# Small attention matmuls that take two tokens at once, cut into pieces among the projections

## The edit

Groups are handled in pairs. A unit is half of each of the two groups: 64 token rows of one and 64 of the other. One score matmul multiplies the queries of two tokens, one of each group, by a key tile of 64 columns that holds the heads of both, with the other group's features zeroed; one value matmul takes the exponentials of two tokens by a value tile of 36 columns, in the same way zeroed. The zeroed tiles are made by ScalarE (KM, VM) with a scale of 0 or 1 per partition, and queries and keys are turned once for a pair (QT, KT), after its odd group. Scores and value products follow two steps behind the projections, not one. The scores of a unit are cut into four pieces between pieces of B1, and are then handled by one maximum, one subtraction and one exponential. After the last group, two units are finished in one step. Rows of x are loaded and stored by units; the buffers of the first two blocks and of the latent weights are laid out anew. The core of the diff:

```diff
--- before.py
+++ after.py
-    ATTN: ("B2", "BE", "B3"),
+    ATTN: ("VM", "B2", "BE", "B3", "L2", "LE", "L3", "LM"),
...
-QK_ATTN = (tuple(f"B1.{j}" for j in range(6)) + tuple(f"B2.{j}" for j in range(4))
-           + tuple(f"B1.{j}" for j in range(6, 12)) + tuple(f"B2.{j}" for j in range(4, 8)))
+QK_ATTN = ("B1.0", "B1.1", "B1.2", "B1.3", "B2.0", "B1.4", "B1.5", "B2.1", "B1.6", "B1.7", "B2.2",
+           "B1.8", "B1.9", "B2.3", "B1.10", "B1.11")
+LAST = {"L2": "B2", "LE": "BE", "L3": "B3", "LM": "VM"}
...
+           QK_ATTN + ("Y.2",) + fill(PV_TURN, (), ("CT",)),
+           parts("B2", 0, 4) + ("C1",) + parts("L2", 0, 4) + parts("B3", 0, 4) + ("WA", "EA")
+           + parts("L3", 0, 4)),
...
-    ATTN: (("B2", "C1", "BY", "WE"), ("B2", "WB", "CT", "BY", "CU", "WE"), ("B2", "BY", "WE"),
-           ("B2", "Y", "CT", "BY", "CU", "WE")),
+    ATTN: (("VM", "B2", "C1", "BY", "WE"), ("VM", "B2", "WB", "CT", "KM", "BY", "CU", "WE"),
+           ("VM", "B2", "BY", "WE"), ("VM", "B2", "Y", "CT", "KM", "BY", "CU", "WE"),
+           ("VM", "B2", "C1", "LM", "L2")),
...
-ATTN_DVE = ("B1q", "B2.0", "B1k", "B2.1", "BE", "B1t.0", "1", "B3.0", "B1t.1", "2", "B3.1",
-            "B3.2", "B1v", "B1w", "3", "WE")
+EVEN_ATTN_DVE = ("B1q", "B2", "B1k", "1", "BE", "2", "B3.0", "B3.1", "B1v", "B1w", "3", "WE")
+ODD_ATTN_DVE = ("B1q", "B2", "B1k", "QT", "1", "BE", "KT", "2", "B3.0", "B3.1", "B1v", "B1w", "3", "WE")
...
 DVE_ORDER = {
-    ATTN: (fill(ATTN_DVE, end=("WA", "EA")), fill(ATTN_DVE, ("EB",), ("CT",), ("CU", "EC")),
-           fill(ATTN_DVE), fill(ATTN_DVE, (), ("CT",), ("CU",))),
+    ATTN: (fill(EVEN_ATTN_DVE, end=("WA", "EA")), fill(ODD_ATTN_DVE, ("EB",), ("CT",), ("CU", "EC")),
+           fill(EVEN_ATTN_DVE), fill(ODD_ATTN_DVE, (), ("CT",), ("CU",)),
+           ("B2", "BE", "L2", "B3.0", "B3.1", "LE", "WA", "EA", "L3.0", "L3.1")),
...
-        if kind in want:
-            out.append((name, int(part) if part else None, phase, t - 1 if kind == "late" else t))
+        lag = 0 if kind != "late" else 1 if phase != ATTN or name in LAST else 2
+        if kind in want and t >= lag:
+            out.append((LAST.get(name, name), int(part) if part else None, phase, t - lag))
...
+def block_rows(k, c, n):
+    g = n % GROUPS
+    if n >= GROUPS:
+        return k.sources[c][g * P:(g + 1) * P, :]
+    pair = k.sources[c][g // 2 * 2 * P:(g // 2 + 1) * 2 * P, :]
+    return pair.rearrange("(g m r) n -> m g r n", g=2, m=2)[g % 2]
...
-    a.qz = sb("qz", [P, 2, H // 2, 2, HD])
+    a.e = sb("e", [P, UNIT, H])
+    a.eT = sb("eT", [P, UNIT, H])
+    a.qT = sb("qT", [P, S, H])
+    a.kT = sb("kT", [P, S, 2, H])
+    a.vTu = sb("vTu", [P, 4, S, HD])
+    a.vT = sb("vT", [P, 2, S // 2, 2, HV])
+    a.top = sb("top", [P, UNIT])
+    a.rs = sb("rs", [P, UNIT])
+    a.part = sb("part", [P, 4])
+    a.ctxt = sb("ctxt", [P, H, HD])
+    both = sb("v_ctxh", [P, S, HD])
+    a.v = a.ctxh = both
+    a.q = sb("q", [P, H, 2, HD])
     a.kd = sb("kd", [P, H, 2, HD])
-    mid = sb.at
...
+    v.tensor_reduce(a.part[:, 0:2], k.ident[:, :].rearrange("p (q g d) -> p g q d", q=GB, g=2),
+                    AX.XY, ALU.add).then_inc(k.vT_ones, 1)
+    v.tensor_reduce(a.part[:, 2:4], k.ident[:, :].rearrange("p (b a d) -> p a b d", b=2, a=2),
+                    AX.XY, ALU.add).then_inc(k.vT_ones, 1)
+    dve.wait_ge(k.vT_ones, 2)
+    for j in range(2):
+        v.memset(a.vT[:, :, :, j, HD + 1:], 0.0).then_inc(k.vT_ones, 1)
+        v.tensor_copy(a.vT[:, :, :, j, HD],
+                      a.part[:, 2 + j:3 + j].unsqueeze(2).broadcast_to([P, 2, S // 2])
+                      ).then_inc(k.vT_ones, 1)
+    dve.wait_ge(k.vT_ones, VT_ONES)
...
 def attention_tensor(pe, nc, k, a, slot, n, part):
-    g = n
     if slot == "B1":
         if part == 0:
-            if g == 0:
+            if n == 0:
                 pe.wait_ge(k.wqkv_low, 3)
             pe.wait_ge(k.yT_high, n + 1)
-            if g == 1:
-                pe.wait_ge(k.qkv_ready, 4)
-            if g >= 2:
-                pe.wait_ge(k.ctx_ready, 5 * (g - 2) + 4)
+            pe.wait_ge(k.q_ready, n)
+            pe.wait_ge(k.k_ready, n)
+            if n > ATTN_LAG:
+                pe.wait_ge(k.ctx_ready, 3 * (n - ATTN_LAG - 1) + 2)
         for i in (2 * part, 2 * part + 1):
             j, at = divmod(i, 3 * KC)
             wpart, xpart = SPLIT[at // KC]
@@ -969,7 +1004,9 @@
         if part == 0:
             pe.wait_ge(k.yTv_ready, 2 * KC * (n + 1))
-            pe.wait_ge(k.e_ready, 2 * g)
+            pe.wait_ge(k.v_ready, n)
+            if n >= ATTN_LAG:
+                pe.wait_ge(k.e_ready, n - ATTN_LAG + 1)
         for i in range(3 * part, 3 * part + 3):
             wpart, xpart = SPLIT[i // KC]
             mm = nc.tensor.matmul(k.pb[:, 0, :], a.yTv[:, xpart, n % 2, i % KC, :],
@@ -978,44 +1015,45 @@
             mm.then_inc(k.b1_done, 1)
     if slot == "B2":
+        p, m = divmod(n, 2)
         if part == 0:
-            pe.wait_ge(k.qkT_ready, 2 * g + 2)
-            pe.wait_ge(k.qkv_ready, 5 * g + 5)
-        m = part // 4
-        if part == 4:
-            pe.wait_ge(k.e_ready, 2 * g + 1)
-        for i in (2 * (part % 4), 2 * (part % 4) + 1):
+            pe.wait_ge(k.qT_ready, p + 1)
+            pe.wait_ge(k.keys_apart, 2 * p + 2)
+            pe.wait_ge(k.v_ready, min(n + ATTN_LAG, GROUPS))
+            pe.wait_ge(k.e_ready, n)
+        for i in (2 * part, 2 * part + 1):
             for b in range(2):
-                q = 2 * m + b
+                rows = slice((2 * m + b) * S, (2 * m + b + 1) * S)
                 for c in range(GB):
-                    rows = slice(q * S, (q + 1) * S)
                     mm = nc.tensor.matmul(
-                        k.pb[c * S:(c + 1) * S, b, m * D // 2 + i * H:m * D // 2 + (i + 1) * H],
-                        a.qT[rows, c * C8 + i, :], a.kT[rows, c * C8 + i, :],
+                        k.pb[c * S:(c + 1) * S, b, i * 2 * H:(i + 1) * 2 * H],
+                        a.qT[rows, c * C8 + i, :],
+                        a.kT[rows, c * C8 + i, :, :].rearrange("p g t -> p (g t)"),
                         start=True, stop=True)
-        if part % 4 == 3:
+        if part == 3:
             mm.then_inc(k.scores_done, 1)
     if slot == "B3":
         if part == 0:
-            pe.wait_ge(k.vT_ready, g + 1)
-            pe.wait_ge(k.vT_ones, 4)
-            pe.wait_ge(k.eT_ready, g + 1)
-            pe.wait_ge(k.qkv_ready, 5 * (g + 1) + 4 if g + 1 < GROUPS else 5 * GROUPS)
-        m = part // 2
-        if part == 2:
-            pe.wait_ge(k.ctx_ready, 5 * g + 2)
-        for i in range(4 * (part % 2), 4 * (part % 2) + 4):
-            for b in range(2):
-                c = 2 * m + b
-                for q in range(GB):
-                    rows = slice(c * S, (c + 1) * S)
-                    mm = nc.tensor.matmul(
-                        k.pb[q * S:(q + 1) * S, 2 + b,
-                             m * D // 2 + i * HV:m * D // 2 + (i + 1) * HV],
-                        a.eT[rows, q * C8 + i, :], a.vT[rows, g % 2, q * C8 + i, :],
-                        start=True, stop=True)
-        if part % 2 == 1:
+            pe.wait_ge(k.vT_ready, 2 * n + 2)
+            pe.wait_ge(k.vT_ones, VT_ONES)
+            pe.wait_ge(k.eT_ready, n + 1)
+            pe.wait_ge(k.q_ready, min(n + ATTN_LAG + 1, GROUPS))
+            pe.wait_ge(k.k_ready, min(n + ATTN_LAG + 1, GROUPS))
+            if n:
+                pe.wait_ge(k.ctx_ready, 3 * (n - 1) + 2)
+        for i in (2 * part, 2 * part + 1):
+            for j in range(2):
+                rows = slice(2 * j * S, 2 * (j + 1) * S)
+                for g in range(2):
+                    for b in range(2):
+                        to = 2 * g + b
+                        out = k.pb[to * S:(to + 1) * S, 2 + j, 0:2 * C8 * HV].rearrange(
+                            "p (a i d) -> p a i d", a=2, i=C8)
+                        mm = nc.tensor.matmul(
+                            out[:, :, i, :], a.eT[rows, (b * C8 + i) * 2 + g, :],
+                            a.vT[rows, g, b * C8 + i, :, :], start=True, stop=True)
+        if part == 3:
             mm.then_inc(k.pv_done, 1)
...
 def attention_scalar(act, nc, k, a, slot, n):
+    if slot == "VM":
+        p, m = divmod(n, 2)
+        act.wait_ge(k.vTu_ready, 2 * p + 2)
+        act.wait_ge(k.vT_ones, VT_ONES)
+        act.wait_ge(k.pv_done, n)
+        for j in range(2):
+            nc.scalar.activation(
+                a.vT[:, :, :, j, 0:HD],
+                a.vTu[:, 2 * (p % 2):2 * (p % 2) + 2, m * S // 2:(m + 1) * S // 2, :], ACT.Copy,
+                scale=a.part[:, 2 + j:3 + j]).then_inc(k.vT_ready, 1)
     if slot == "B2":
-        for m in range(2):
-            e = a.e[:, m * 2 * C8:(m + 1) * 2 * C8, :]
-            act.wait_ge(k.e_ready, 2 * n + m + 1)
-            nc.scalar.activation(e, e, ACT.Exp, scale=float(HD) ** -0.5).then_inc(k.exp_done, 1)
+        e = a.e[:, :, :].rearrange("p n t -> p (n t)")
```

(186 more changed lines are left out.)

17 lines of the change are left out of this document (8 added, 9 removed).

## The computation

```python
x = x + L0_attn(L0_cond(x, cond_512, ...), wq, bq, wk, bk, wv, bv, ...)
x = x + L0_ffn(L0_cond2(x, cond_512, ...), ...)
x = x + L1_attn(L1_cond(x, cond_512, ...), ...)
x = x + L1_ffn(L1_cond2(x, cond_512, ...), ...)

# L0_attn: H = 32 heads, D = 16
q = (hidden_states @ wq.T + bq).reshape(B, S, H, D)
k = (hidden_states @ wk.T + bk).reshape(B, S, H, D)
v = (hidden_states @ wv.T + bv).reshape(B, S, H, D)
scores = jnp.einsum('bshd,bstd->bsht', q, k) / np.sqrt(D)
probs = jax.nn.softmax(scores, axis=-1)
context = jnp.einsum('bsht,bstd->bshd', probs, v).reshape(B, S, E)
```

## The kernel as it stood

| what | us |
|---|---|
| median of three runs | 2690.71 (2688.62 to 2690.95) |
| the profiled execution's own time | 2695.11 |
| its span in the profile | 2693.0 |
| TensorE matmul busy | 2467.0 (92%), 50288 instructions |
| TensorE weight load busy | 1826.4 (68%) |
| VectorE busy | 1603.5 (60%) |
| ScalarE busy | 754.6 (28%) |
| GpSimd busy | 169.0 (6%) |
| chain of work that ended last | TensorE 75%, VectorE 14%, issue 7%, ScalarE 3% |

### Its profile

The page is one execution under the profiler, slowest core; times in us unless marked ns, Lnnn a source line. Parts: engine busy times, 40 slices in busy tenths (PEclk is TensorE's granted clock), DMA queues, the critical chain, the costliest instruction groups (busy, mean ns, idle before and its releaser), DMA issues.

```text
span 2693.0 us, 108463 instructions
## 1 busy us (share of the span) xinstructions
PE 2467.0 (92%) x50288; PEld 1826.4 (68%) x50288; DVE 1603.5 (60%) x3295; ACT 754.6 (28%) x1655; POOL 169.0 (6%) x210
## 2 busy tenths in 40 slices
PE   5899989998988999989999999999999999899998
PEld 3666656666656656567777777777777777667676
DVE  5766666666665555556666666666666666634343
ACT  2222222212212222223322322332323233233332
POOL 1000000000001112110000000000000000000000
PEclk8999999998988999999999999999999999999999
DMA  4111111101104344312222222222222222312121
GB/s 130 39 43 43 51 39 43 43 27 43 43 27 140 106 133 156 111 64 72 80 95 68 92 80 96 80 86 75 96 76 81 75 80 96 99 64 80 64 65 55
DMA packets 104866, 204.33 MB, mean 76 GB/s; under 512 B 8288, under 2 KB 11872, under 8 KB 104160
## 3 DMA queue, kind: packets, MB, share of 16 engines
q1 hardware_dynamic: 104416, 197.39, 22.5%
HBM read 159.62 MB, written 37.75 MB: 73 GB/s over the span
## 4 chain that ended last, share of the span: by engine, by line
PE 75%; DVE 14%; issue 7%; ACT 3%; SPq 0%; DMA 0%; DVEq 0%; ACTq 0%
PE ps L593 13%; PE ps L1636 10%; PE ps L367 10%; PE ps L964 7%; PE ps L1572 5%; PE ps L975 4%; PE ps L280 4%; PE ps L1586 4%; PE ps L1013 3%; PE ps L992 3%; PE ps L312 2%; PE ps L381 2%; PE ps L296 1%; PE ps L1621 1%; DVE scores L1762 1%
## 5 line engine op out<-in xcount | busy, mean ns | idle before, releaser
L1572 PE MATMUL ps<-qaT,wq 128*128 128x256 f32 x2560 | 340.4, 286 | 37.5 <-DVE qf L1743 19.9
L1572 PEld LDWEIGHTS ps<-qaT,wq 128*128 128x128 f32 x2560 | 314.7, 189 | 73.9 <-DVE qf L1743 29.4
L367 PE MATMUL ps<-x,wm 32*32 32x508 f32 x7168 | 282.8, 624 | 13.7 <-issue 11.6
L1636 PE MATMUL ps<-wvo,oT 128*128 128x512 f32 x1024 | 267.9, 402 | 1.1 <-ACT oT L1723 1.1
L1636 PEld LDWEIGHTS ps<-wvo,oT 128*128 128x128 f32 x1024 | 187.9, 189 | 44.6 <-issue 9.5
L1743 DVE TENSOR_TENSOR qf<-ps,rope_turned 128x512 f32<-128x512 f32 x256 | 163.0, 678 | 85.5 <-PE ps L1572 85.5
L964 PE MATMUL ps<-wqkv_parts,yTs 128*128 128x512 f32 x768 | 201.0, 412 | 0.9 <-ACT yTs L422 0.3
L367 PEld LDWEIGHTS ps<-x,wm 32*32 32x32 f32 x7168 | 112.9, 105 | 128.3 <-issue 103.6
L964 PEld LDWEIGHTS ps<-wqkv_parts,yTs 128*128 128x128 f32 x768 | 144.3, 195 | 44.9 <-issue 13.5
L1043 ACT ACTIVATE e<-e 128x512 f32<-128x512 f32 x64 | 40.4, 631 | 458.5 <-DVE e L1093 458.5
L1729 ACT ACTIVATE scores<-scores,rms 128x256 f32<-128x256 f32 x128 | 58.1, 501 | 373.2 <-DVE scores L1771 373.0
(11 more groups left out here) (228 smaller groups left out, 3834.2 us busy)
## 6 DMA issues: line engine op xcount, KB each, us to landing
wvo_low<-wvo_low SPq DMA_DIRECT2D x64, 1024.0 KB, 5.6
x_after<-xres SPq DMA_DIRECT2D x96, 256.0 KB, 3.3
xin<-x_after SPq DMA_DIRECT2D x24, 1024.0 KB, 5.8
xres<-x_after SPq DMA_DIRECT2D x96, 256.0 KB, 2.6
xin<-x SPq DMA_DIRECT2D x8, 1024.0 KB, 5.5
xres<-x SPq DMA_DIRECT2D x32, 256.0 KB, 2.8
latent_stage<-w_o SPq DMA_DIRECT2D x8, 1024.0 KB, 5.6
out<-xres SPq DMA_DIRECT2D x32, 256.0 KB, 2.0
```

The source lines that it names most:

```text
L367: mm = nc.tensor.matmul(k.pc[b * S:(b + 1) * S, g, EDGE:D - EDGE], k.wm[rows, b, near, :], k.x2[rows, b, at:at + IN], start=near == 0, sto ...
L1572: mm = nc.tensor.matmul(k.pb[:, 2 + kind, j * T2:(j + 1) * T2], lhsT, rhs, start=m == 0, stop=m == len(factors) - 1)
L1636: mm = nc.tensor.matmul(k.pb[:, g, :], l.oT[:, int(kind == 1), g, hp, :], l.wvl[:, hp, :] if kind == 2 else l.wvo[:, 4 * c + hp, :], start ...
```

## A guess before measuring

TensorE was taken to bound the attention stage. Savings of 1.3 + 1.5 + 0.8 us less 0.7 us were netted at 2.1 to 2.7 us in 32 groups, 67 to 86 us; less waits and drain, 2640 us, range 2598 to 2685.

## Measured

Change in run time: -4.6%.

The kernel after takes 2566.28 us (median, 2564.89 to 2568.31) against 2690.83 us before: 124.6 us less, a ratio of 0.9537 (95% interval 0.9521 to 0.9554).

What follows compares the result with a forecast made beforehand.

Steps and rivals of the forecast that it cites:

- Their own time: TensorE's score and value matmuls in attention: halved counts at hardly more time each save 1.3 + 1.5 us per group.
- Stops inside runs: TensorE's issue idle before the value products, 1.6 us per group: about half, 0.8 us, goes if it follows instruction number.
- The cuts of the projection: Projections on TensorE, five runs instead of two: three more cuts, felt on both sides, cost 0.7 us per group.
- New waits on the longer softmax: Attention groups with the short convolution step may wait 1 to 2 us for the whole-unit softmax, 10 to 25 us in all.
- The rival of 3 us in every group: Attention: longer softmax and masked-copy chain shows in every group, 96 us outweighing the gain, about 2710 us; chance of slower 0.10.
- The drain of two units: End of the attention stage: the last two units, drained together, cost about 10 us.

## Review

### Why the prediction was right in direction and wrong in size

The main cause is the halved number of small matmuls on TensorE. With the old order kept and only that number halved (columns doubled), the kernel took 2540.69 us, more than the whole gain; with all of the change kept and only the old number put back (each small matmul cut in two) it took 2715.26 us, and the gain was gone. The number acts in three ways, and the forecast, of 51 us, had the first, at most half of the second and none of the third.

- **Their own time.** Forecast: 2.8 us less for each group, as a doubled matmul costs hardly more than a single one. Measured over 28 of the 32 groups: 5.21 to 2.84 us, so 2.4 less (2.3 if the one set of value products that falls outside the 28 groups is counted). Right in kind, a little too large: from start to start a score matmul went from 9.5 to 12.1 ns, where the forecast had 10.4 to 11.
- **Stops inside runs.** Forecast: half of 1.6 us goes, "if it follows the number of instructions". This step failed: 1.96 us became 0.15, nearly all of it. Before, 55 such stops lie in 28 groups, 54.9 us together, and after, 5 with 4.2 us. In each, TensorE had run out of instructions: all 55 ended 1.2 to 1.6 us after the landing of a packet of the queue that brings them. Such a packet holds about 130 records of small matmuls with their weight loads, which TensorE works off in 1.2 to 1.3 us, while packets landed at least 3.2 us apart. So what stops a run is not in proportion to the number: it depends on whether small matmuls follow each other faster than the packets come, and with half as many among the same projections and convolutions they seldom do. The value products are their main place: with these alone cut in two again the kernel took 2661.54 us, and the stops and the slower work around them came back.
- **The clock.** The step left out of the sum altogether. Projections of the values, convolutions and turns, with the same counts before and after, went from 9.72 to 8.39 us for each group: 1.33 us, 43 us in 32 groups. The granted clock of the 28 groups rose from 0.93 to 0.97. In steps of 1 us it lay under 0.95 in 19 stretches before and in 6 after; of the 19, all but one began at or soon behind a stop inside a run. The forecast took the work around for fixed and does not name the clock; the same 64 matmuls of one convolution step took 2.86 us behind a stop before (at 635.36 us), and 1.56 us in the kernel after (at 147.08 us). Of the 6 stretches after, one lay behind a stop inside a run and five behind a wait of 2.5 to 2.7 us ahead of a run.
- **The cuts of the projection.** Forecast: 0.7 us for each group. Measured: 0.44 us more in the projection than before, where part of it ran at the low clock; with the pieces put into one run the projection took 0.63 us less, and the kernel 2548.26 us, 18 us less. Right, so the part of the change named "in pieces" costs time.
- **New waits on the longer softmax.** Forecast: 10 to 25 us, in groups with a short convolution step. Right in kind: 1.0 us more for each group, 32 us. Of four groups, the two odd ones, where the query transpose stands ahead of the turn of the exponentials, wait 2.5 and 1.1 us, and one even group 0.9 us. But with only the number of small matmuls halved, and softmax and order as before, the waits already rose by 0.6 us, so a faster TensorE meets part of them without the longer softmax; no run separates the two. The rival of 3 us in every group, 96 us, did not come. The profile calls most of it issue; that it is VectorE shows only in the timeline, where the turn ends 0.2 us ahead of the matmul.
- **The drain of two units.** Forecast: 10 us. Measured: about 4 us, with the set of value products that had been left over in it.

Put together: the forecast's own terms make 2.8 + 0.8 - 0.7 = 2.9 us for each group, 93 us in 32 groups; it wrote 2.1 to 2.7 us, 67 to 86 us, with no reason for the difference, and took some 25 us off for waits and drain. Measured were (2.37 + 1.81 - 0.44) x 32 = 120 us, plus 43 us by the clock, less 36 us of waits and drain. That makes some 126 us of the 130 us between the two profiled executions (124.6 us between the medians). The slip in the sum is small beside what the stops and the clock were short of: 1.0 and 1.3 us for each group.

What stays open: whether the clock falls because of the stop or because of the many small matmuls around it. Both came and went together in the kernels that were measured. A wait of about 2.5 us ahead of the value products stands in six sets of four groups (four share one set of convolutions). In the kernel after, the low clock followed it in four of the six, and with the matmuls cut in two in all six, so an idle time alone does not decide it.

### What to carry to other kernels

Count instructions, not only columns, where many small matmuls follow each other: half the records of twice the columns cost little more each, and may also end stops, and a low clock that all the work around pays for. Look at the place of an idle time called issue: in the middle of a run of equal instructions it was the supply of instructions in every case of this stage, ahead of a run it was mostly a wait for another engine. When work that a change does not touch gets faster or slower, compare its time per record and the granted clock before looking for another cause.

### What the runs showed of the hardware

The longest stops come while x is loaded: 4.12 us at 625 to 630 us, with the load of x issued at 622.62 us and 181 GB/s on the DMA engines, and 2.31 to 2.87 us at the same place of four other sets of four groups, against 0.2 to 2.0 us for the others. The packet of instructions that ended the stop of 4.12 us took 1.07 us, as others did, but started only 1.6 us after the stop had begun; for 52 of the 55 stops it was under way before the stop began. The transfer of instructions and that of data seem to share something; no run here shows what.

A small matmul on a block of 32 by 32 takes the same time of its engine with 32 columns as with 18 (64 records from start to next start in 0.66 us, 128 in 1.22 us, so about 10 ns each), and not much more with 64 (32 records in 0.38 us, 12 ns each).
